# Attention block: k's high part is copied to its second tile by ScalarE, and the transfers of the low parts are reordered

## The diff under test

ScalarE, after its eviction into `q_both`, waits for its own write and copies k's high part from the lower half of `q_both` to the lower half of `k_twice`. SyncE makes one transfer of k's high part in place of two, from the lower half of `k_twice` to the upper. The transfer of q's low part is issued ahead of that of k's low part and has no wait for k's transfer. The first row-max matmul of a head waits for k's transfer of the first half as well.

```diff
+        k_hi_done = sem("k_hi_done")
-        n_k_dma = last(HEADS, 32)
+        n_k_dma = last(HEADS, 16)
...
             def spread_high(b, h, half):
 
-                sp.wait_ge(qk_hi_done, n_qk(b, 2 * h + half))
+                sp.wait_ge(k_hi_done, n_qk(b, 2 * h + half))
                 cols = (h % 2, half_cols[half])
-                for to in (slice(0, DK), slice(DK, P)):
-                    sp.dma_start(k_twice[(to, *cols)].bitcast(F32),
-                                 q_both[(slice(DK, P), *cols)].bitcast(F32)).then_inc(k_in[half], 16)
+                sp.dma_start(k_twice[(slice(0, DK), *cols)].bitcast(F32),
+                             k_twice[(slice(DK, P), *cols)].bitcast(F32)).then_inc(k_in[half], 16)
...
                 sp.wait_ge(qk_lo_done, n_qk(b, i))
+                sp.dma_start(q_both[(slice(DK, P), *cols)].bitcast(F32),
+                             qk_low[0:DK, :].bitcast(F32)).then_inc(low_out, 16)
                 sp.dma_start(k_low[(slice(0, DK), *cols)].bitcast(F32),
                              qk_low[DK:P, :].bitcast(F32)).then_inc(low_out, 16)
-                sp.wait_ge(k_in[half], n_k_dma(b, h))
-                sp.dma_start(q_both[(slice(DK, P), *cols)].bitcast(F32),
-                             qk_low[0:DK, :].bitcast(F32)).then_inc(low_out, 16)
...
                 nc.scalar.activation(q_both[(slice(None), *cols)], side_bank(("qk", h, half)), ACT.Identity,
                                      bias=b_qk[:, h:h + 1]).then_inc(qk_hi_done, 1)
+                act.wait_ge(qk_hi_done, n_qk(b, 2 * h + half))
+                nc.scalar.activation(k_twice[(slice(DK, P), *cols)], q_both[(slice(DK, P), *cols)].bitcast(F32),
+                                     ACT.Copy).then_inc(k_hi_done, 1)
...
-                if i == 4:
-                    pe.wait_ge(k_in[1], n_k_dma(b, h))
+                if i in (0, 4):
+                    pe.wait_ge(k_in[i // 4], n_k_dma(b, h))
```

## What the kernel has to compute

```python
xt = x.reshape(B, C, N).transpose(0, 2, 1)            # 16 x 1024 x 512, float32
qkv = (xt @ W_qkv + b_qkv).reshape(B, N, 8, 3 * 64)
q, k, v = jnp.split(qkv, 3, axis=-1)
attn = softmax(einsum('bihd,bjhd->bhij', q, k) * 64 ** -0.5)
res = einsum('bhij,bjhd->bihd', attn, v).reshape(B, N, 512) @ W_out + b_out + xt
x = res.transpose(0, 2, 1).reshape(B, C, H, W)
y = relu6(w_guide @ mean(x over H, W)); y = relu6(batch_norm(w_fuse @ y))
return x + y[:, :, None, None]
```

## Where the time went without the edit

| | before |
|---|---|
| time, median of three | 4437.0 us |
| the profiled execution: its own time / its span | 4429.48 us / 4427.7 us |
| TensorE matmul, busy | 4145.1 us (94%) |
| VectorE, busy | 3515.9 us (79%) |
| GpSimd, busy | 3164.0 us (71%) |
| ScalarE, busy | 3158.4 us (71%) |
| DMA, mean busy share of the span, queue of SyncE and ScalarE (q1) | 21.1%, 218.24 MB |
| granted TensorE clock, mean | 0.981 |
| ScalarE's eviction into `q_both`, 256 times | 691 ns each |
| VectorE's `qk_low`, 256 times | 750 ns each |
| `k_twice<-q_both` transfers, 512 times | 2.6 us from issue to landing |
| `q_both<-qk_low` transfers, 256 times | 2.2 us from issue to landing |

### One profiled run, no edit

The page is one execution under the profiler, slowest core; times in us unless marked ns, Lnnn a source line. Parts: engine busy times, 40 slices in busy tenths (PEclk is TensorE's granted clock), DMA queues, the critical chain, the costliest instruction groups (busy, mean ns, idle before and its releaser), DMA issues.

```text
span 4427.7 us, 79717 instructions
## 1 busy us (share of the span) xinstructions
PE 4145.1 (94%) x17448; PEld 3209.7 (72%) x17448; DVE 3515.9 (79%) x6100; ACT 3158.4 (71%) x5897; POOL 3164.0 (71%) x2504
## 2 busy tenths in 40 slices
PE   7999999999999999999999999999999998999997
PEld 5777776777767777777777777777777776777775
DVE  5878878789787887878878788787888877788786
ACT  4767767678676786767867677676777767777676
POOL 3867867678676785767867678676786767768676
PEclk9999999999999999999999999999999999999998
DMA  3223223232232322323223232222323223232231
GB/s 97 77 63 89 61 56 90 64 90 59 61 89 59 93 60 65 85 68 90 59 74 76 61 94 63 79 68 63 88 62 88 66 61 85 62 93 61 58 90 49
DMA packets 243790, 322.81 MB, mean 73 GB/s; under 512 B 107952, under 2 KB 109488, under 8 KB 243248
## 3 DMA queue, kind: packets, MB, share of 16 engines
q1 hardware_dynamic: 203312, 218.24, 21.1%
q10 hardware_dynamic: 39936, 98.60, 6.8%
HBM read 113.26 MB, written 34.60 MB: 33 GB/s over the span
## 4 chain that ended last, share of the span: by engine, by line
PE 62%; DMA 15%; issue 7%; DVE 6%; ACT 3%; SPq 2%; POOL 2%; ACTq 0%; DVEq 0%; POOLq 0%
PE ps_p L1149 11%; PE ps_p L1181 9%; PE ps_s L1211 7%; PE ps_s L1212 7%; PE ps_o L1225 7%; PE ps_o L1230 7%; DMA k_twice<-q_both 6%; PE ps_p L1128 6%; PE ps_s L1168 6%; DMA q_both<-qk_low 3%; DMA den_sp<-side 3%; DMA rcp_dram<-rcp_sp 2%; DVE top_half L928 1%; DVE ps_t L983 1%; ACT p_raw L781 1%
## 5 line engine op out<-in xcount | busy, mean ns | idle before, releaser
L581 POOL TENSOR_TENSOR p_lo<-p_raw,p_hi 128x512 fp32r<-128x512 f32 x1792 | 2286.8, 1291 | 710.8 <-ACT p_raw L781 684.0
L928 DVE TENSOR_REDUCE top_half<-ps_p 128x1 f32<-128x512 f32 x2048 | 1398.9, 686 | 411.0 <-PE ps_p L1181 405.8
L767 ACT ACTIVATE p_hi<-ps_s 128x512 fp32r<-128x512 f32 x2048 | 1222.6, 597 | 587.0 <-PE ps_s L1212 536.1
L983 DVE TENSOR_TENSOR ps_t<-ps_t,p_raw 128x512 f32<-128x512 f32 x1536 | 1061.8, 691 | 92.6 <-ACT p_raw L781 87.9
L781 ACT ACTIVATE p_raw<-ps_s 128x512 f32<-128x512 f32 x1792 | 1071.5, 598 | 3.9 <-DVE ps_t L983 3.9
L1181 PE MATMUL ps_p<-k_twice,q_both 128*128 128x512 f32 x2048 | 838.4, 413 | 167.5 <-DMA q_both<-qk_low 106.9
L1211 PE MATMUL ps_s<-q_both,k_twice 128*128 128x512 f32 x2048 | 825.8, 403 | 55.8 <-issue 21.6
L1230 PE MATMUL ps_o<-p_lo,vv 128*128 128x512 f32 x2048 | 815.8, 398 | 2.2 <-POOL p_lo L581 2.2
L1225 PE MATMUL ps_o<-p_hi,vv 128*128 128x512 f32 x2048 | 817.7, 399 | 0.0
L1212 PE MATMUL ps_s<-q_shift,k_low 65*128 65x512 f32 x2048 | 815.7, 398 | 0.0
L1181 PEld LDWEIGHTS ps_p<-k_twice,q_both 128*128 128x128 f32 x2048 | 388.4, 190 | 387.3 <-issue 138.3
(11 more groups left out here) (109 smaller groups left out, 5340.2 us busy)
## 6 DMA issues: line engine op xcount, KB each, us to landing
k_twice<-q_both SPq DMA_DIRECT2D x512, 128.0 KB, 2.6
k_low<-qk_low SPq DMA_DIRECT2D x256, 128.0 KB, 2.6
q_both<-qk_low SPq DMA_DIRECT2D x256, 128.0 KB, 2.2
q_shift<-q_both SPq DMA_DIRECT2D x256, 128.0 KB
side<-rcp_dram SPq DMA_DIRECT2D x256, 128.0 KB, 3.5
acc<-in_x_dram ACTq DMA_DIRECT2D x64, 512.0 KB, 5.8
out_dram<-acc ACTq DMA_DIRECT2D x64, 512.0 KB, 2.9
gate_w<-in_x_dram ACTq DMA_DIRECT2D x75, 256.0 KB, 2.7
```

The costliest lines, as they stand in the source:

```text
L581: nc.gpsimd.tensor_tensor(out=p_lo[:, g % LO_BUFS, :], in0=p_raw[:, g % RAW_BUFS, :], in1=p_hi[:, g % HI_BUFS, :].bitcast(F32), op=ALU.sub ...
L767: nc.scalar.activation(p_hi[:, g % HI_BUFS, :], ps_s[:, g % SCORE_BANKS, :], ACT.Exp, scale=SCALE).then_inc(p_hi_done, 1)
L928: nc.vector.tensor_reduce(out=top_half[:, 4 * half + block, kh:kh + 1], in_=side_bank(("max", h, i)), op=ALU.max, axis=AX_X).then_inc(max_ ...
L983: nc.vector.tensor_tensor(out=p_sum[:, :] if kt == KT - 1 else ps_t[:, :], in0=ps_t[:, :], in1=p_raw[:, g % RAW_BUFS, :], op=ALU.add).then ...
```

## Measured

The kernel now needs 2.8% less time.

| | before | after |
|---|---|---|
| time, median of five runs | 4437.0 us (4431.3 to 4441.0) | 4311.1 us (4300.6 to 4319.0) |
| ratio, with its 95% interval | | 0.972 (0.9703 to 0.9738) |
| the profiled execution: its own time / its span | 4429.48 / 4427.7 us | 4319.04 / 4317.0 us |
| TensorE matmul, busy / the rest of the span | 4145.1 / 282.6 us | 4119.9 / 197.1 us |
| ScalarE, busy | 3158.4 us | 3328.9 us |

The kernel is 2.8% faster, 126 us by the medians; the forecast was 65 us. Of the 110.7 us between the two profiled spans, 85.5 us are idle time of TensorE and 25.2 us its busy time.

What follows compares the result with a forecast made beforehand. The prediction took TensorE, busy for 94% of the span, to bound the kernel. With 85 us of its waits gone and 20 us lost to ScalarE's copies, about -65 us net, it forecast 4372 us, range 4330 to 4425.

Steps and rivals of the forecast that it cites:

- TensorE bounds the kernel and its largest wait is that for q's low part: TensorE, busy for 94% of the span: its row-max matmul waits 106.9 us in 47 waits for q's low part.
- After an eviction q's low part lands 2.2 us sooner, as read from one stall: SyncE's transfers after ScalarE's eviction: q's low part lands after 4.3 us instead of 6.9, k's copy after 4.7 us.
- Some 85 of the 107 us of that wait go: Row-max matmul's wait for q's low part: 85 of 107 us gone; the longest stalls, 4.4 us, keep a rest.
- ScalarE's copies cost 20 us, since its idle time absorbs most of them: ScalarE: 256 copies, 154 us of busy time, mostly absorbed by 536.1 us idle before its exponentials; 20 us taken as cost.
- Part of the saved stall comes back as another wait: Where ScalarE, VectorE and GpSimd take turns on the chain, part of the saved stall returns as another wait; no size given.
- The net is 85 - 20 = 65 us: Whole kernel: 85 us of stall won, 20 us lost to ScalarE's copies, net about -65 us; faster given 0.86.

## Afterwards

### Why the forecast had the direction right and the size too small

The forecast was 65 us less; 126 us were measured. The main cause: the first row-max matmul of a head waited 116.8 us in all for q's low part and k's copy and now waits 30.0 us, and with these stalls went most of the slow matmuls that followed them: what TensorE lost in steps at half the granted clock fell from 66.7 to 23.2 us. Two parts of the change do this, each worth about the same. With only the old wait in front of q's low part put back, and its old order, the kernel took 4372.9 us where the kernel before took 4422.9 us on the same chip, 1.1% less in place of 2.8%: the wait is worth 1.7%, about 76 us (55 to 97 by the ends of the intervals). With a transfer of nearly the old size added again, for which no matmul waits, it took 4381.4 us against 4426.3 us: one transfer less in the queue is worth 1.66%, about 74 us (49 to 98). Both runs brought half-clock steps back, to 46.2 and 48.5 us. ScalarE's copy takes 29 us: without it the kernel took 4277.1 us against 4426.3 us. 76 + 74 - 29 = 121 us, of 126 us measured; that the sum comes so near is partly luck, as its terms are uncertain by more than 20 us each, and in the waits the two parts add up to more than the whole (57.0 and 46.0 us against 86.8).

Point by point:

- *TensorE bounds the kernel and its largest wait is that for q's low part.* Right: its idle time fell from 282.6 to 197.1 us.
- *After an eviction q's low part lands 2.2 us sooner, as read from one stall.* On that stretch the path came out as forecast (4.3 us to the landing of q's low part, 4.3 measured), but the wait at its end had been only 0.39 us. Of the 106.9 us, 101 were 31 longer waits, for the first and the fifth head of an image, where q's low part landed 8 to 12 us after the eviction. No such stall was followed back.
- *Some 85 of the 107 us of that wait go.* Right in size, with luck in it: with the smaller wait for k's copy, 86.8 us went. The forecast read the way to it as the wait alone and named the transfer that leaves the queue without a price. With such a transfer added again, the wait for the low parts rose from 29.0 to 74.3 us; q's low part went out 0.9 us later behind its issue, and took 2.6 us to land in place of 2.4.
- *ScalarE's copies cost 20 us, since its idle time absorbs most of them.* The size is near the measured 29 us (6 to 53), but the total of the idle time is no measure of it: a second copy of 0.63 us behind the first cost 101 of its 161 us, while ScalarE still waited 367.6 us for scores elsewhere. That a copy is absorbed by the idle time at its very place fits both runs; no run moved a copy to show it.
- *Part of the saved stall comes back as another wait.* Not as stalls: those of TensorE together fell by 101.7 us. What came back are 33.9 us of delays shorter than a matmul's record: 21.4 us before, 55.3 after, and 10.9 in the changed kernel without ScalarE's copy.
- *The net is 85 - 20 = 65 us.* This is the step that failed: a stall was priced by its idle time alone. In the kernel before, a stall of 3.48 us was followed by twelve matmuls in 4.34 us at a granted clock of 0.65 and 0.50, against 2.72 us for the next twelve. Summed from the matmul starts, the steps at half clock lost 66.7 us before and 23.2 us after, a gain of 43.5 us that the sum had no term for. With 101.7 us of stalls and 33.9 us lost to the shorter delays, that is the 111 us between the two profiled executions. The other 15 us of the medians' difference are the spread of executions: the one profiled after was the slowest of its five, the one profiled before lay 8 us under its median.

The Trainium skill, in TensorE: Matmul & The Clock Gate, section "HAM oscillation — how this bites in real kernels", describes waits for transfers after which matmuls start at half rate, and charges half of the throttled time. The traces agree: the mean clock of eight kernels falls as their waits for these transfers grow, from 0.996 at 12.9 and 15.2 us to 0.976 at 166.8 us. An estimate by that rule from the mean clocks, 4427.7 x 0.019 = 84 us before and 4317.0 x 0.008 = 35 us after, lies above the 66.7 and 23.2 us of the steps; its gain of 50 us is near their 43.5.

For the queue, the Trainium skill, in DMA: Bandwidth & Descriptors, section "Queues, rings and completion order", says that each DMA engine takes up the descriptors of a ring in their order. The run with one more transfer in front is in line with it, but does not show it: what was issued behind that transfer landed 0.2 us later after its own issue, and the larger delay, 0.9 us, came before the issue.

Still open: how the worth of wait and transfer splits if only the wait goes. The copies of k read the rows that q's low part overwrites, so the wait could not be taken away without ScalarE's copy, and this was not tried. Open too is what a transfer costs by its issue and what by its bytes.

### What to carry to other kernels

Price a stall of TensorE as its idle time and the slow matmuls behind it: the first stretch after the stall, beside the next one, gives the second term from the trace before; count behind how many of the stalls it stands (26 of 47 here). Follow back one of the stalls that make up most of the sum, not one that the chain happens to show. A transfer that is issued ahead of an urgent one in the same queue is part of the urgent one's way, its issue first of all, so count it when it goes or comes. An engine's idle time in total does not tell whether it can take added work; look at the next thing that waits for that engine at the place of the work, at the weight loads too.

### What the runs showed of the hardware that was not expected

- A ScalarE copy within the on-chip memory takes 629 ns for 32 rows of 512 as it does for 64 rows: between these two the number of rows made no difference.
- One transfer of 126 KB that nothing waits for, 256 times, cost 74 us, 0.29 us each, on a queue whose transfers kept the DMA engines busy for 18.4% of the span without it. Its issue alone held SyncE for 0.81 us. The mean also hides the places: in a seam of the changed kernel the stretch in which TensorE stood still for 2.31 us had a DMA share of 1.00 (the busy times by stretch):

```profile
2160.00:2164.00 4.00, 1.69 (x8) 1.11 (x7) 0.08 (x1) 1.86 (x3) 2.52 (x2) 1.00 1.00 235
```

- The mean clock can rise while a kernel gets slower: with the second copy it was 0.996 at 2.3% more time. There the steps at half clock lost 8.5 us in place of 23.2, while the stalls grew from 176.5 to 249.7 us by short waits, those for score banks of 0.9 us at most.
